# Gate weights awaited later, tokens sent in three batches, and loops with an announced branch in a two-layer graph kernel

## The chip, the cores and the metric

One core of a Trainium2 chip runs the whole program in one launch. The metric is the device time of that launch in microseconds (us), the median of three runs. Traces come from one separately profiled execution; times in them count from the start of its span.

## The reference

1250 nodes of width 768 and 40,000 edges pass two blocks of a graph network. Block 0 is LayerNorm, then a two-layer GAT plus a linear attention, then a small tree of 21 nodes as feed-forward. Block 1 is LayerNorm, then a GCN plus a Performer attention, and then a transformer layer of its own, on which the edit bears:

```
x = x + attention(layer_norm(x, ln1_w), c_attn_w, c_proj_w)      # causal, 12 heads
x_ln = layer_norm(x, ln2_w)
logits = x_ln @ w_g.T                                             # 8 experts
top_vals, top_idx = top_k(logits, 2); probs = softmax over the two
slot = how many earlier (token, choice) pairs chose the same expert; valid if slot < 312
dispatched[e, slot] = x_ln[token]
h = gelu(dispatched @ c_fc[e]);  out[e] = h @ c_proj_e[e]         # 768 -> 3072 -> 768
return x + sum over both choices of probs * out[e, slot]
```

All of it is in float32.

## The kernel before

The kernel is a row of stages ("phases"). In each, every engine has its own program, engines meet through semaphores, and a barrier of all engines ends the stage. GpSimd begins a stage by clearing the semaphores of the one before (L265). Nodes are cut into 10 tiles of 125 rows (`TP`, `NT`). A float32 product is three matmuls of split parts: each operand is a high part (made by ScalarE) and a low part (full minus high, made by VectorE), in `split_product` (L142), whose matmuls all carry L149.

Three stages are touched.

**The first projection stage** (`projection_norms_phase`, L3278) multiplies the Performer's output by a 768 x 768 matrix (L3230), adds it to x (L3243), takes two LayerNorms, writes x and z to memory and turns the normed tile for the next stage. x and z lie in three buffers each, by `t % 3`. SyncE issues all its DMAs in one order: per tile the x store (L3308), the z store when z is made, then a wait for the x store to have landed (L3312), then the fetch of tile t + 3.

**The routing stage** (`projection_route_phase`, L3388) does the same product on the causal attention's output. Per tile VectorE adds z, takes the moments, and makes `centred` and `xn` (L3612, L3616). TensorE turns `xn` (L3468), and multiplies it by the 8 gate columns (`gate_logits`, L3478) two tiles behind the product. GpSimd adds the tile to `out` in memory with an accumulating DMA (L3449), and the z buffer is fetched anew only when that has landed (L3431). TensorE waits at the head of the stage for both weight loads, ln2_w and gate_w (L3491), and for five constants that GpSimd makes (L3492).

Routing goes in two halves of five tiles (`HALVES`). For a half, `choose` (L3545, VectorE) copies the logits out of their one PSUM bank and finds the two best experts by a chain of small dependent steps, `slots` (L3482, TensorE) counts the earlier choices by four matmul instructions a tile, ScalarE takes an exponential (`ratios`, L3518), and `place` (L3576, VectorE) makes the destination rows for choice 0, then choice 1. The bank is given back by the first instruction of `choose`. choose(0) follows VectorE's tile 7, slots(0) TensorE's tile 8, and place(0) VectorE's tile 8. GpSimd sends the first half's rows to the buffer `xbuf` in memory with ten indirect DMAs (L3453), after the last out-add, and waits at the end of the stage until they have landed (L3458). SyncE also loads the first three blocks of expert weights (3 x 1.5 MB, L3435) in this stage.

**The experts' stage** (`experts_phase`, L2836) begins with the second half's ten sends on GpSimd (L2882) and then 20 table sends (L2887). SyncE waits for the ten (L2924) and loads expert 0's tokens (L2916). TensorE turns them (L2978), and runs for each of 8 experts 12 pieces of `hidden` (L2948) and `project` (L2958). Seven experts are in a hardware loop on each engine and the eighth is written out (`per_expert`, L2869). In the loop, `hidden` of the next expert's piece 0 comes ahead of the back edge, as do the turns of y (L3004); `hidden` of piece 1 is the first work after it.

Of the kernel before, what the change touches and what calls it, by code (L numbers as in the profile page):

```python
# [31 lines left out]
TP = 125  # L32
NT = N // TP
D = 768
# [30 lines left out]
HALVES = [(0, 5), (5, NT)]  # L65
# [2770 lines left out]
def experts_phase(p, xn, raw, xbuf, dest, entry, table, out):  # L2836
# [4 lines left out]
    with Phase(p, "experts") as f:  # L2841
# [13 lines left out]
        scattered, entered, slots_in, token_ready, y_ready = (f.sem(s) for s in ("scattered", "entered", "slots_in", "token_ready", "y_ready"))  # L2855
# [58 lines left out]
        def _(sp):  # L2914
# [9 lines left out]
            sp.wait_ge(scattered, 16 * 2 * (HALVES[1][1] - HALVES[1][0]))  # L2924
# [353 lines left out]
def projection_norms_phase(p, yT, x_from, x_to, z_to):  # L3278

    with Phase(p, "proj1") as f:  # L3280
        proj = Projection(f, p, yT, "proj1", range(6))
        norm = TileStats(f)
        x, z, xn = (f.sb(s, [TP, 3, D]) for s in ("x", "z", "xn"))
        w = f.sb("w", [TP, D])
        w_in, z_ready, normed, dve_step = f.sem("ln_w_in"), f.sem("z_ready"), f.sem("normed"), f.sem("dve_step")
        x_in, x_out, z_out = ([f.sem(f"{s}{b}") for b in range(3)] for s in ("x_in", "x_out", "z_out"))
# [11 lines left out]
        def _(sp):  # L3298
            def fetch(t):
                sp.dma_start(x[:, t % 3, :], x_from[t * TP:(t + 1) * TP, :]).then_inc(x_in[t % 3], 16)  # L3300

            proj.load(sp)
            for t in range(3):
                fetch(t)
            sp.dma_start(w[:], p.d["ln1_w"].partition_broadcast(TP)).then_inc(w_in, 16)
            for t in range(NT):
                proj.ring.await_emptied(sp, 0, 2 * t + 1)
                sp.dma_start(x_to[t * TP:(t + 1) * TP, :], x[:, t % 3, :]).then_inc(x_out[t % 3], 16)  # L3308
                sp.wait_ge(z_ready, t + 1)
                sp.dma_start(z_to[t * TP:(t + 1) * TP, :], z[:, t % 3, :]).then_inc(z_out[t % 3], 16)  # L3310
                if t + 3 < NT:
                    sp.wait_ge(x_out[t % 3], 16 * (t // 3 + 1))  # L3312
                    fetch(t + 3)
            for t in range(NT - 3, NT):
                sp.wait_ge(x_out[t % 3], 16 * (t // 3 + 1))
# [37 lines left out]
        def _(dve):  # L3353
# [10 lines left out]
            for t in range(NT):  # L3364
                b = t % 3
                dve.wait_ge(x_in[b], 16 * (t // 3 + 1))
                proj.add(dve, t, x[:, b, :])
                norm.moments(dve, step, t, x[:, b, :])
# [8 lines left out]
                dve.tensor_scalar(z[:, b, :], x[:, b, :], norm.mv[:, t, 0:1], norm.scale[:, t, 0:1],  # L3377
# [10 lines left out]
def projection_route_phase(p, yT, z_from, xn, xbuf, out, dest, entry, moves):  # L3388


    with Phase(p, "proj2") as f:
# [21 lines left out]
        made, gap_ready, ratio_ready, counted, dest_ready, scattered = (  # L3413
            f.sem(s) for s in ("made", "gap_ready", "ratio_ready", "counted", "dest_ready", "scattered"))
        log = f.ring("log", [6], ["dve"] * 2)
        sums = f.ring("sums", [7], ["dve"] * 2)
# [3 lines left out]
        def _(sp):  # L3420
# [18 lines left out]
        def _(pool):  # L3439
# [10 lines left out]
            for c in range(2):  # L3450
                pool.wait_ge(dest_ready, c + 1)
                for t in range(*HALVES[0]):
                    pool.indirect_dma_start(  # L3453
                        xbuf[:, :], bass.IndirectOffsetOnAxis(ap=dest[:, c, t:t + 1], axis=0),
                        xn[:, t, :], None).then_inc(scattered, 16)
            for t in range(NT - 3, NT):
                pool.wait_ge(z_out[t % 3], 16 * (t // 3 + 1))
            pool.wait_ge(scattered, 16 * 2 * (HALVES[0][1] - HALVES[0][0]))  # L3458

        @block.tensor  # L3460
        def _(pe):
# [10 lines left out]
            def gate_logits(t):  # L3472
                g = t // 5
                if t == HALVES[g][0]:
# [7 lines left out]
            def slots(g):  # L3482
                pe.wait_ge(counted, g + 1)
                sums.acquire(pe, 0, g)
                for t in range(*HALVES[g]):
# [17 lines left out]
            gate_logits(NT - 1)  # L3503
            slots(1)

        @block.scalar
        def _(act):
# [10 lines left out]
            def ratios(g):  # L3518
                a, b = HALVES[g]
# [5 lines left out]
            for t in range(NT):  # L3525
# [5 lines left out]
                if t == 7:  # L3531
                    ratios(0)
            copies(NT - 1)
            ratios(1)

        @block.vector
        def _(dve):
# [4 lines left out]
            def flat(a, g):  # L3542
                return a[:, HALVES[g][0]:HALVES[g][1], :].rearrange("p t e -> p (t e)")

            def choose(g):  # L3545
                a, b = HALVES[g]
# [29 lines left out]
            def place(g):  # L3576
                a, b = HALVES[g]
# [28 lines left out]
            dve.wait_ge(w_in, 32)  # L3606
            for t in range(NT):
# [12 lines left out]
                if t == 7:  # L3620
                    choose(0)
                if t == 8:
                    place(0)
            dve.wait_ge(normed, NT)
            choose(1)
            place(1)


def build(nc, d, out):
    with ExitStack() as ctx:  # L3630
# [58 lines left out]
        dest, entry = hold("dest", [TP, 2, NT], I32), hold("entry", [TP, 2, NT, 2], I32)  # L3689
        raw = hold("experts_raw", [128, RS, RAW], top=True)  # L3690
        xn = hold("xn_3", [TP, NT, D], top=True)
        projection_route_phase(p, yT, z_saved, xn, xbuf, out, dest, entry,
                               moves=[(raw[:, c, :], d["experts"][c, :, :]) for c in range(RS)])
        drop(yT)
        experts_phase(p, xn, raw, xbuf, dest, entry, table, out)
# [66 lines left out]
```

## Time and profile before

| | us |
|---|---|
| median of 3 runs (lowest to highest) | 4312.02 (4310.61 to 4313.27) |
| the profiled execution | 4310.39 |
| its span | 4308.7 |
| TensorE busy (share) | 3691.1 (86%) |
| VectorE busy | 2168.8 (50%) |
| ScalarE busy | 1620.9 (38%) |
| GpSimd busy | 310.1 (7%) |
| mean granted TensorE clock | 0.925 |

The span reaches from the first to the last instruction. The first projection stage lies at 2389 to 2493, the routing stage at 3041 to 3187, and the experts' stage from there to the end. [...] Busy shares are means over all stages; which wait ends last has to be read stage by stage.

### The profile page before, as it was taken

The numbers are of one execution on the slowest core, as the hardware profiler recorded it, in microseconds if no ns is written. First come the engines' busy times: TensorE is split into PE (matmuls) and PEld (weight loads), VectorE is DVE, ScalarE is ACT, GpSimd is POOL, SyncE is SP. The second block draws the span as 40 slices with busy tenths as digits, with TensorE's granted clock in tenths as the row PEclk, the third lists the DMA queues.
The fourth block names the chain that finished last, engine by engine and source line by source line (L and its number), as shares of the span: only waits on it lengthen the run. The fifth ranks groups of instructions, "written<-read, shape, count | busy, mean of one in ns | idle before, by whom it ended". The sixth has DMA issues, their size and how long they took to land. (4 is left out here: it accounts for less than half of the span.)

```text
span 4308.7 us, 62591 instructions
## 1 busy us (share of the span) xinstructions
PE 3691.1 (86%) x22862; PEld 3271.3 (76%) x22862; DVE 2168.8 (50%) x4457; ACT 1620.9 (38%) x3209; POOL 310.1 (7%) x226
## 2 busy tenths in 40 slices
PE   5779788789998597898988879998739999999998
PEld 2367677789998486876766856666639999999998
DVE  7799233466664754234443624444534444545443
ACT  8442223266664532033333224344213333333332
POOL 1034000100000000100000000000040000000000
PEclk9989898899999787999998889999859999999999
DMA  3033211222220100200000310000444444444442
GB/s 126 1 132 131 96 46 36 104 65 82 95 78 20 59 37 26 96 12 22 11 0 0 115 51 12 12 12 1 122 111 146 151 153 143 160 154 154 159 150 87
DMA packets 114920, 341.28 MB, mean 79 GB/s; under 512 B 39752, under 2 KB 65121, under 8 KB 99326
## 3 DMA queue, kind: packets, MB, share of 16 engines
q1 hardware_dynamic: 104602, 322.39, 21.4%
q0 software_dynamic: 10080, 15.58, 2.1%
q8 instruction: 167, 2.74, 0.3%
q14 instruction: 71, 0.57, 0.0%
HBM read 271.80 MB, written 69.80 MB: 79 GB/s over the span
## 5 line engine op out<-in xcount | busy, mean ns | idle before, releaser
L149 PE MATMUL psC<-experts_xT_hi,experts_fc_hi 128*128 128x312 f32 x1152 | 358.5, 311 | 25.6 <-DVE experts_xT_lo L3094 14.5
L149 PE MATMUL psC<-experts_xT_lo,experts_fc_hi 128*128 128x312 f32 x1152 | 357.2, 310 | 0.0
L149 PE MATMUL psC<-experts_xT_hi,experts_fc_lo 128*128 128x312 f32 x1152 | 356.6, 310 | 0.0
L3065 DVE TENSOR_TENSOR experts_pr_lo<-experts_raw,experts_pr_hi 128x1536 fp32r<-128x1536 f32 x96 | 168.8, 1758 | 265.5 <-ACT experts_pr_hi L3018 265.5
L3018 ACT CAST experts_pr_hi<-experts_raw 128x1536 fp32r<-128x1536 f32 x96 | 142.0, 1479 | 298.1 <-PE psB L149 298.1
L149 PEld LDWEIGHTS psC<-experts_xT_hi,experts_fc_hi 128*128 128x128 f32 x1152 | 220.6, 192 | 28.7 <-DVE experts_xT_lo L3094 16.1
L3024 ACT ACTIVATE experts_h<-psC 128x312 f32<-128x312 f32 x192 | 82.9, 432 | 406.8 <-PE psC L149 406.7
L149 PEld LDWEIGHTS psC<-experts_xT_hi,experts_fc_lo 128*128 128x128 f32 x1152 | 221.3, 192 | 0.0
L149 PEld LDWEIGHTS psC<-experts_xT_lo,experts_fc_hi 128*128 128x128 f32 x1152 | 220.6, 192 | 0.0
L3065 DVE TENSOR_TENSOR experts_fc_lo<-experts_raw,experts_fc_hi 128x1536 fp32r<-128x1536 f32 x96 | 168.7, 1757 | 49.3 <-ACT experts_fc_hi L3015 45.7
L149 PE MATMUL psA<-gat_e_hi,gat_h_hi 125*128 125x250 f32 x600 | 168.4, 281 | 25.5 <-DVE gat_e_lo L1600 25.5
L149 PE MATMUL psA<-experts_hT_hi,experts_pr_hi 128*128 128x312 f32 x576 | 177.0, 307 | 0.0
L149 PE MATMUL psA<-experts_hT_lo,experts_pr_hi 128*128 128x312 f32 x576 | 176.0, 306 | 0.0
L149 PE MATMUL psA<-experts_hT_hi,experts_pr_lo 128*128 128x312 f32 x576 | 175.9, 305 | 0.0
L149 PE MATMUL psB<-experts_hT_lo,experts_pr_hi 128*128 128x312 f32 x576 | 175.7, 305 | 0.0
L149 PE MATMUL psB<-experts_hT_hi,experts_pr_lo 128*128 128x312 f32 x576 | 175.4, 305 | 0.0
L149 PE MATMUL psB<-experts_hT_hi,experts_pr_hi 128*128 128x312 f32 x576 | 175.3, 304 | 0.0
L149 PE MATMUL psA<-gat_e_lo,gat_h_hi 125*128 125x250 f32 x600 | 168.4, 281 | 0.0
L149 PE MATMUL psA<-gat_e_hi,gat_h_lo 125*128 125x250 f32 x600 | 167.8, 280 | 0.0
L3080 DVE CAST experts_hT_hi<-experts_h 128x624 fp32r<-128x624 f32 x96 | 46.5, 485 | 225.7 <-ACT experts_h L3024 225.7
L3015 ACT CAST experts_fc_hi<-experts_raw 128x1536 fp32r<-128x1536 f32 x96 | 141.5, 1474 | 22.1 <-SPq L2923 18.4
L149 PE MATMUL psC<-xT_hi,causal_w_hi 128*128 128x500 f32 (+1 forms) x324 | 125.5, 387 | 23.8 <-DVE causal_w_lo L184 17.5
(584 smaller groups left out, 10820.0 us busy)
## 6 DMA issues: line engine op xcount, KB each, us to landing
experts_raw<-in_experts SPq DMA_DIRECT2D x96, 1536.0 KB, 6.6
gat_at<-AT_saved SPq DMA_DIRECT2D x20, 610.4 KB
h_hi_saved<-heads_h_hi SPq DMA_DIRECT2D x20, 500.0 KB
h_lo_saved<-heads_h_lo SPq DMA_DIRECT2D x20, 500.0 KB
gat_h_hi<-h_hi_saved SPq DMA_DIRECT2D x16, 625.0 KB
gat_h_lo<-h_lo_saved SPq DMA_DIRECT2D x16, 625.0 KB
x<-in_x SPq DMA_DIRECT2D x20, 375.0 KB
xbuf<-adj_zeros SPq DMA_DIRECT2D x24, 312.0 KB
```

Of the source, the lines that this page charges most:

```text
L149: mm = pe.matmul(out, a[k][x], b[k][y], start=(first and k == 0 and m == 0), stop=(last and k == n - 1 and m == 2))
L3015: act.copy(fc[0][:, (c + n) % 2, :, :], fc_raw(c + n)).then_inc(fc_hi_ready, 1)
L3018: act.copy(pr[0][:, (c + n) % 2, :, :], pr_raw(c + n)).then_inc(pr_hi_ready, 1)
L3024: work.give(act.activation(h[:, c % 2, b, :], work.bank(u)[:, 0:CAP], ACT.Gelu), u)
L3065: dve.tensor_tensor(out, full, high.bitcast(F32), ALU.subtract).then_inc(ready, 1)
L3080: dve.tensor_copy(hT[0][:, s, :, :], h[:, s, :, :]).then_inc(h_hi_ready, 1)
```

## The change

In the first projection stage x gets a fourth buffer, the LayerNorm weights are loaded ahead of the first three x tiles, and the fetch of tile t + 3 moves ahead of the z store and waits for the x store of tile t - 1.

In the routing stage the LayerNorm weights' load moves ahead of the z fetches; the gate weights get a semaphore of their own, which TensorE awaits at tile 2, with the constants. The tiles are routed in batches of 4, 3 and 3. choose(0), place(0) and slots(0) move to tiles 5, 6 and 6, choose(1) to tile 8, and place(1), slots(1) and all of batch 2 behind the last tile. GpSimd issues batch 0's sends after the out-add of tile 7 and the rest at the end of the stage. Nobody waits for them there: their semaphore `sent` outlives the stage, and SyncE waits for all 20 ahead of the x load.

In the experts' stage the ten sends are gone, and the four engines' loops are built with `hint_back_edge=True`: the first instruction of each iteration announces the branch that closes the loop.

```diff
-HALVES = [(0, 5), (5, NT)]
+BATCHES = [(0, 4), (4, 7), (7, NT)]
@@ experts_phase
-            with eng.Fori(0, E - 1) as e:
+            with p.nc.Fori(0, E - 1, engines=bass.OrderedEngineSet([eng.engine]), hint_back_edge=True) as e:
...
-            for c in range(2):
-                for t in range(*HALVES[1]):
-                    pool.indirect_dma_start(
-                        xbuf[:, :], bass.IndirectOffsetOnAxis(ap=dest[:, c, t:t + 1], axis=0),
-                        xn[:, t, :], None).then_inc(scattered, 16)
...
-            sp.wait_ge(scattered, 16 * 2 * (HALVES[1][1] - HALVES[1][0]))
+            sp.wait_ge(sent, 16 * 2 * NT)
@@ projection_norms_phase
             proj.load(sp)
+            sp.dma_start(w[:], p.d["ln1_w"].partition_broadcast(TP)).then_inc(w_in, 16)
             for t in range(3):
                 fetch(t)
-            sp.dma_start(w[:], p.d["ln1_w"].partition_broadcast(TP)).then_inc(w_in, 16)
             for t in range(NT):
                 proj.ring.await_emptied(sp, 0, 2 * t + 1)
-                sp.dma_start(x_to[t * TP:(t + 1) * TP, :], x[:, t % 3, :]).then_inc(x_out[t % 3], 16)
+                sp.dma_start(x_to[t * TP:(t + 1) * TP, :], x[:, t % 4, :]).then_inc(x_out[t % 4], 16)
+                if t + 3 < NT:
+                    if t:
+                        sp.wait_ge(x_out[(t - 1) % 4], 16 * ((t - 1) // 4 + 1))
+                    fetch(t + 3)
                 sp.wait_ge(z_ready, t + 1)
                 sp.dma_start(z_to[t * TP:(t + 1) * TP, :], z[:, t % 3, :]).then_inc(z_out[t % 3], 16)
-                if t + 3 < NT:
-                    sp.wait_ge(x_out[t % 3], 16 * (t // 3 + 1))
-                    fetch(t + 3)
@@ projection_route_phase, sync
             proj.load(sp)
+            sp.dma_start(w[:], p.d["ln2_w"].partition_broadcast(TP)).then_inc(w_in, 16)
             for t in range(3):
                 fetch(t)
-            sp.dma_start(w[:], p.d["ln2_w"].partition_broadcast(TP)).then_inc(w_in, 16)
-            sp.dma_start(wg[:], p.d["gate_w"].rearrange("p (k n) -> p k n", k=KC)).then_inc(w_in, 16)
+            sp.dma_start(wg[:], p.d["gate_w"].rearrange("p (k n) -> p k n", k=KC)).then_inc(wg_in, 16)
@@ gpsimd
+            def send(g):
+                for c in range(2):
+                    pool.wait_ge(dest_ready, 2 * g + c + 1)
+                    for t in range(*BATCHES[g]):
+                        pool.indirect_dma_start(
+                            xbuf[:, :], bass.IndirectOffsetOnAxis(ap=dest[:, c, t:t + 1], axis=0),
+                            xn[:, t, :], None).then_inc(sent, 16)
+
             for t in range(NT):
                 proj.ring.await_emptied(pool, 0, 2 * t + 1)
                 pool.dma_start(out[t * TP:(t + 1) * TP, :], z[:, t % 3, :], accum_op=ALU.add).then_inc(z_out[t % 3], 16)
-            (ten sends of HALVES[0])
+                if t == 7:
+                    send(0)
+            send(1)
+            send(2)
             for t in range(NT - 3, NT):
                 pool.wait_ge(z_out[t % 3], 16 * (t // 3 + 1))
-            pool.wait_ge(scattered, 16 * 2 * (HALVES[0][1] - HALVES[0][0]))
@@ tensor
-            pe.wait_ge(w_in, 32)
-            pe.wait_ge(made, 5)
             for t in range(NT):
                 proj.product(pe, t)
                 if t:
                     turn(t - 1)
+                if t == 2:
+                    pe.wait_ge(wg_in, 16)
+                    pe.wait_ge(made, 5)
                 if t >= 2:
                     gate_logits(t - 2)
-                if t == 8:
+                if t == 6:
                     slots(0)
+            slots(1)
             gate_logits(NT - 2)
             turn(NT - 1)
             gate_logits(NT - 1)
-            slots(1)
+            slots(2)
@@ scalar
-                if t == 7:
+                if t == 6:
                     ratios(0)
+            ratios(1)
             copies(NT - 1)
-            ratios(1)
+            ratios(2)
@@ vector
-            dve.wait_ge(w_in, 32)
+            dve.wait_ge(w_in, 16)
...
-                if t == 7:
+                if t == 5:
                     choose(0)
+                if t == 6:
+                    place(0)
                 if t == 8:
-                    place(0)
+                    choose(1)
             dve.wait_ge(normed, NT)
-            choose(1)
             place(1)
+            choose(2)
+            place(2)
```

In the diff, a line in brackets stands for the five-line loop of L3450 to L3455, which the new `send` replaces.

## Rows read from the trace of the kernel before

**Rows 1.** TensorE's waits, 2600 us to the end: total, times, longest.

```profile
PE psC L2978 <- DMA experts_x<-xbuf: 55.6, 1, 55.6
PE psA L149 <- DMA proj_wg<-in_gate_w: 22.7, 1, 22.7
PE psC L149 <- issue: 11.1, 6, 2.1
```

**Rows 2.** Timeline, head of the routing stage: start, us, engine, operation, [idle before <- releaser].

```profile
3045.59 5.95 SPq L3428 DMA_DIRECT2D proj_wg<-in_gate_w  x1
3051.80 0.96 DVE L3225 TENSOR_TENSOR proj_w_lo<-proj_w_raw,proj_w_hi 128x768 fp32r<-128x768 f32 x1 [0.40 <-ACT proj_w_hi L3211]
3062.51 0.68 PE L149 MATMUL psA<-proj_w_hi,proj_y_hi 128*125 128x384 f32 x1 [22.66 <-DMA proj_wg<-in_gate_w]
3071.45 0.56 DVE L3248 TENSOR_TENSOR proj_z<-psA,proj_z 125x384 f32<-125x384 f32 x1 [2.49 <-PE psA L149]
```

**Rows 3.** First projection stage: timeline, SyncE's waits, one stretch with DMA share and GB/s.

```profile
2397.30 2.89 DVE L3225 TENSOR_TENSOR proj_w_lo<-proj_w_raw,proj_w_hi 128x768 fp32r<-128x768 f32 x3 [1.03 <-ACT proj_w_hi L3211]
2405.04 0.56 DVE L3248 TENSOR_TENSOR proj_x<-psA,proj_x 125x384 f32<-125x384 f32 x1 [2.68 <-PE psA L149]
...
SPq L3300 <- DMA out<-proj_x: 48.6, 7, 8.5
...
2398.00:2492.00 94.00, 73.34 (x411) 71.18 (x411) 62.99 (x142) 19.59 (x42) 0.00 (x0) 0.88 0.32 126
```

**Rows 4.** Timeline of TensorE, tiles 6 to 9; one stretch with granted clock behind POOL.

```profile
3117.91 0.80 PE L3468 MATMUL psB<-ident,xn 125*128 125x125 f32 x6
3126.29 0.80 PE L3468 MATMUL psB<-ident,xn 125*128 125x125 f32 x6
3131.24 2.69 PE L3478 MATMUL psC<-proj_wg,proj_xT 128*125 128x8 f32 x12 [4.15 <-DVE proj_logits L3551]
3142.72 0.80 PE L3468 MATMUL psB<-ident,xn 125*128 125x125 f32 x6
3156.31 0.80 PE L3468 MATMUL psB<-ident,xn 125*128 125x125 f32 x6
...
3147.00:3152.00 5.00, 5.00 (x18) 5.00 (x18) 3.79 (x26) 0.00 (x0) 0.00 (x0) 0.50 0.17 32
```

**Rows 5.** Timeline and chain of waits, from the last xn to expert 0's tokens.

```profile
3159.97 0.62 DVE L3616 TENSOR_SCALAR xn<-proj_centred,proj_scale 125x768 f32<-125x768 f32 x1
3165.51 0.20 DVE L3551 COPY proj_logits<-psC 125x40 f32<-125x40 f32 x1 [4.92 <-PE psC L3478]
3172.37 1.18 POOL L3453 DMA_INDIRECT xbuf<-xn,dest  x1 [0.30 <-issue]
3173.92 0.57 PE L3488 MATMUL psC<-proj_earlier,ones 125*125 125x8 f32 x2
3177.85 0.17 DVE L3595 CAST dest<-proj_tmp 125x5 int32<-125x5 f32 x1
3190.63 1.23 POOL L2882 DMA_INDIRECT xbuf<-xn,dest  x1 [17.07 <-issue]
3192.38 1.75 DVE L3065 TENSOR_TENSOR experts_fc_lo<-experts_raw,experts_fc_hi 128x1536 fp32r<-128x1536 f32 x1
...
3204.42 15.90 DMA xbuf<-xn,dest
3220.33 9.68 DMA experts_x<-xbuf
```

**Rows 6.** Chain of waits at two expert boundaries; the instruction queue over one iteration, 3378 to 3511.

```profile
3366.92 6.96 PE psC L149 x36
3377.47 5.43 PE psC L149 x36
4167.36 5.43 PE psC L149 x36
4174.75 5.17 PE psC L149 x36
...
q8 instruction: 8, 0.13, 0.4%
```

More of the change, by code:

```diff
@@ L2833, with experts_phase @@
 RAW = KC * HW + HW // 128 * D
-def experts_phase(p, xn, raw, xbuf, dest, entry, table, out):
+def experts_phase(p, raw, xbuf, dest, entry, table, out, sent):
     with Phase(p, "experts") as f:
@@ L2854, in experts_phase @@
         slots, token = f.sb("slots", [CT, E * 3, 2], I32), f.sb("token", [CT, E * 3], I32)
-        scattered, entered, slots_in, token_ready, y_ready = (f.sem(s) for s in ("scattered", "entered", "slots_in", "token_ready", "y_ready"))
+        entered, slots_in, token_ready, y_ready = (f.sem(s) for s in ("entered", "slots_in", "token_ready", "y_ready"))
         x_in, y_out = f.sem("x_in"), f.sem("y_out")
@@ L3282, in projection_norms_phase @@
         norm = TileStats(f)
-        x, z, xn = (f.sb(s, [TP, 3, D]) for s in ("x", "z", "xn"))
+        x = f.sb("x", [TP, 4, D])
+        z, xn = (f.sb(s, [TP, 3, D]) for s in ("z", "xn"))
         w = f.sb("w", [TP, D])
         w_in, z_ready, normed, dve_step = f.sem("ln_w_in"), f.sem("z_ready"), f.sem("normed"), f.sem("dve_step")
-        x_in, x_out, z_out = ([f.sem(f"{s}{b}") for b in range(3)] for s in ("x_in", "x_out", "z_out"))
+        x_in, x_out, z_out = ([f.sem(f"{s}{b}") for b in range(4)] for s in ("x_in", "x_out", "z_out"))
         hi_ready = f.sem("hi_ready")
@@ L3299, in fetch @@
             def fetch(t):
[L3300 removed]
+                sp.dma_start(x[:, t % 4, :], x_from[t * TP:(t + 1) * TP, :]).then_inc(x_in[t % 4], 16)
             proj.load(sp)
+            sp.dma_start(w[:], p.d["ln1_w"].partition_broadcast(TP)).then_inc(w_in, 16)
             for t in range(3):
                 fetch(t)
[L3305 removed]
             for t in range(NT):
                 proj.ring.await_emptied(sp, 0, 2 * t + 1)
[L3308 removed]
+                sp.dma_start(x_to[t * TP:(t + 1) * TP, :], x[:, t % 4, :]).then_inc(x_out[t % 4], 16)
[3 more added lines that the diff above has]
+                    fetch(t + 3)
                 sp.wait_ge(z_ready, t + 1)
                 sp.dma_start(z_to[t * TP:(t + 1) * TP, :], z[:, t % 3, :]).then_inc(z_out[t % 3], 16)
[L3311 to L3313 removed]
+            for t in range(NT - 4, NT):
+                sp.wait_ge(x_out[t % 4], 16 * (t // 4 + 1))
             for t in range(NT - 3, NT):
[L3315 removed]
                 sp.wait_ge(z_out[t % 3], 16 * (t // 3 + 1))
@@ L3364, in _ @@
             for t in range(NT):
[L3365 to L3368, printed above, removed]
+                a, b = t % 4, t % 3
+                dve.wait_ge(x_in[a], 16 * (t // 4 + 1))
+                proj.add(dve, t, x[:, a, :])
+                norm.moments(dve, step, t, x[:, a, :])
                 if t:
@@ L3385, in _, with projection_route_phase @@
             turned.await_emptied(dve, 0, 2 * NT - 1)
-def projection_route_phase(p, yT, z_from, xn, xbuf, out, dest, entry, moves):
+def projection_route_phase(p, yT, z_from, xn, xbuf, out, dest, entry, sent, moves):
     with Phase(p, "proj2") as f:
@@ L3412, in projection_route_phase @@
         slot, valid, row, trash, tmp = col("slot"), col("valid"), col("row"), col("trash"), col("tmp")
[L3413 to L3416, printed above, removed]
+        made, gap_ready, ratio_ready, counted, dest_ready, wg_in = (
+            f.sem(s) for s in ("made", "gap_ready", "ratio_ready", "counted", "dest_ready", "wg_in"))
+        log = f.ring("log", [6], ["dve"] * len(BATCHES))
+        sums = f.ring("sums", [7], ["dve"] * len(BATCHES))
         block = f.block()
@@ L3472, in gate_logits @@
             def gate_logits(t):
-                g = t // 5
-                if t == HALVES[g][0]:
+                g = next(g for g, (a, b) in enumerate(BATCHES) if t < b)
+                if t == BATCHES[g][0]:
                     log.acquire(pe, 0, g)
@@ L3484, in slots @@
                 sums.acquire(pe, 0, g)
-                for t in range(*HALVES[g]):
+                for t in range(*BATCHES[g]):
                     o = sums.bank(g)[0:TP, t * E:(t + 1) * E]
@@ L3518, in ratios @@
             def ratios(g):
-                a, b = HALVES[g]
+                a, b = BATCHES[g]
                 act.wait_ge(gap_ready, g + 1)
@@ L3542, in flat @@
             def flat(a, g):
-                return a[:, HALVES[g][0]:HALVES[g][1], :].rearrange("p t e -> p (t e)")
+                return a[:, BATCHES[g][0]:BATCHES[g][1], :].rearrange("p t e -> p (t e)")
             def choose(g):
-                a, b = HALVES[g]
+                a, b = BATCHES[g]
                 n = b - a
@@ L3576, in place @@
             def place(g):
-                a, b = HALVES[g]
+                a, b = BATCHES[g]
                 dve.wait_ge(ratio_ready, g + 1)
@@ L3689, in build @@
         dest, entry = hold("dest", [TP, 2, NT], I32), hold("entry", [TP, 2, NT, 2], I32)
+        sent = ctx.enter_context(nc.semaphore("sent"))
         raw = hold("experts_raw", [128, RS, RAW], top=True)
         xn = hold("xn_3", [TP, NT, D], top=True)
-        projection_route_phase(p, yT, z_saved, xn, xbuf, out, dest, entry,
+        projection_route_phase(p, yT, z_saved, xn, xbuf, out, dest, entry, sent,
                                moves=[(raw[:, c, :], d["experts"][c, :, :]) for c in range(RS)])
         drop(yT)
-        experts_phase(p, xn, raw, xbuf, dest, entry, table, out)
+        experts_phase(p, raw, xbuf, dest, entry, table, out, sent)
 def blocks_of(w, n):
```

8 lines of the change are left out of this document (1 added, 7 removed).

## The prediction

> **What bounds the kernel now.** The page says TensorE is busy 86% of the span, and its chain of waits is TensorE's expert products almost throughout. That names the engine, not what this edit is worth, so the waits of TensorE from 2600 us to the end come first [rows 1]. Four of them lie in the edited code: 22.7 us once, for the gate weights' load; 55.6 us once, for expert 0's tokens; 11.1 us in six waits that end with no releaser ("issue"), in the experts' loop; and one of 4.15 us for the logits' bank [rows 4]. The reader is then to see, engine by engine, what follows each wait. Everything else in the experts is back-to-back matmuls and moves only as a block.
>
> **Part 1, the first projection stage (x in four buffers, its fetch ahead of the z store, LayerNorm weights loaded first).** VectorE and SyncE do wait there: SyncE 48.6 us in seven waits for the x store before it may fetch the next x [rows 3]. But over the 94 us from 2398 to 2492 the DMA engines are at a share of 0.32 at 126 GB/s, 32% in each slice. 0.32 is about 5 of 16 engines, and they never rest. The stage moves 31 transfers of 125 rows x 3 KB (384,000 bytes): ten x in, ten x out, ten z out and the broadcast weights, 11.9 MB; at the 131 GB/s of a full slice that is 91 us. The stage ends when the last store lands, so a deeper buffer only fills the gaps: 94 - 91 = 3 us at most. I take half, 1.5 us (0 to 3).
> [...]
>
> **Part 2, the gate weights awaited later.** Before, TensorE starts the first product at 3062.51, when the gate weights (issued at 3045.59) have landed [rows 2]. Without that wait it follows VectorE's w_lo blocks, of which the last starts at 3051.80 and takes 0.96: 3052.8. How long from there? The twin stage shows the same start with no such wait: last w_lo at 2400.2 (2397.30 + 2.89), second half of tile 0 added at 2405.04 [rows 3], so 4.85 us. Product 0 then ends at 3052.8 + 4.85 = 3057.6 instead of 3071.45 [rows 2]: 13.8 us earlier.
> What is late next? z of tile 0 now queues behind the ln weights. The last weight block had landed by about 3051; two transfers at 384,000 / 131 GB/s = 2.9 us each put z at 3056.8, just inside 3057.6. The gate weights stay last of five small-engine transfers, 3062 as before, and are wanted only after product 2, about 3071. The five constants of GpSimd are ready by 3055. So the gain is 13.8, 11 if z is 3 us late, 14.5 at best.
>
> **Part 3, batches of 4, 3, 3 instead of 5, 5, up to tile 9.** In steady state a tile takes TensorE 8.3 us (turn rows 3117.91 and 3126.29 [rows 4]). At tile 7 the logits of tile 5 need the bank that VectorE frees only in choose(0), after its own tile 7: TensorE idles 4.15 us. The clock then shows 0.50: twelve logit matmuls take 2.69 instead of 1.4, and product 8 ends at 3142.72 where 3126.29 + 8.3 = 3134.6 was due. That is 8.1 us lost. Now choose(0) follows tile 5 and the bank is wanted after product 6: VectorE reaches it 5 us after product 5, TensorE 10 us after it. The wait goes, all 8.1. For the later bank change (tile 7) the same holds with choose(1) after tile 8. slots(0) at tile 6 needs choose(0) finished: 9.1 us after product 5 against TensorE's 10.2, a margin of only 1.1 us. The slots still cost what they cost at tile 8: 13.6 us from 3142.72 to 3156.31, half of it at clock 0.50 [rows 4], after some 3.5 us of narrow matmuls. I keep that slow stretch, moved to tile 6, with 16 matmuls instead of 20: 13.2, so 0.3 us less. Sum 8.4 us (4.2, the idle alone, to 11, with no slow stretch).
> Tile 9's xn thus ends at 3160.6 - 13.8 - 8.4 = 3138.4. GpSimd's eight sends of batch 0 come after out-add 7: 8 x 1.48 = 11.9 us [rows 5], during which out-adds 8 and 9 are queued behind them. Nobody waits for those but the stage's end. z of tile 9 is fetched before the sends begin. So they cost nothing; without that cover it would be one transfer, about 3 us.
>
> **Part 4, from the last xn to expert 0's tokens.** Count from the end of xn of tile 9, 3160.6 [rows 5].
> Before: logits 9 at +4.9; slots(1) end at 3174.5, +13.9; last destination at 3178.0, +17.4. But the stage also waits for the first ten sends to land, and only 36 semaphore clears later does GpSimd start the second ten, at 3190.63, +30.0. The last is issued at 3204.42 (+43.8), lands 15.9 later (+59.7), the x load takes 9.7: +69.4.
> After: TensorE has turn 8, logits 7, slots(1) and logits 8 between product 9 and turn 9, about 5.8 us of narrow work against 4.3 for xn 9. So logits 9 come 1.5 us later: +6.4. place(1) (4.5 us of VectorE steps) fits below that. choose(2), 4.1 us (4.6 before, two adds fewer): +10.5. slots(2), 12 matmuls at the 4.4/20 us each of before: 2.7, +13.2. Destinations of c = 0 1.9 later, +15.1, of c = 1 +16.7. GpSimd issues batch 1 from +3 to +12, then three sends from +15.2 and three from +19.7; the last starts at +22.7. No barrier lies ahead of them. Landing: before, ten sends in 14 us landed 15.9 after the last was issued, with table sends right behind; the first ten landed within 14.8 (the barrier at 3187.2). Here the last six come after a pause, and the table sends start only some 4 us behind. I take 13 (8 to 18): +35.7; with the same x load +45.4. Gain 69.4 - 45.4 = 24.0 us. It is 15 if sends of two batches drain in series, 30 at best. ScalarE's and VectorE's first expert weights take 7 us after the barrier (about +25), so they are ready at +32, hidden under the load. What would be late next is they, if tokens came by +32. The table sends follow 3.4 us after the barrier as before and are wanted an expert later.
>
> **Part 5, the announced branch.** TensorE waits on "issue" exactly six times, 11.1 us, and the loop takes its back edge six times. The waits stand between hidden(e, 0) and hidden(e, 1). From the chain [rows 6]: 3366.92 to 3377.47 is 10.6 us; the last expert, reached by falling through, has 4167.36 to 4174.75, 7.4 us. Over the six the excess is 15.8 us: 11.1 idle, the rest slower matmuls around it. Per iteration the instruction queue moves eight or nine packets [rows 6], so the body is fetched anew each time and its first page is missing at the branch. If the page is fetched ahead, the idle goes except about 0.1 us a branch: 10.5; of the slower matmuls I give back one: 11.5 us (0 if the announcement does nothing, 15.8 if a back edge costs no more than falling through). On ScalarE and VectorE the rows show no such wait, so nothing there.
> [...]
>
> **Sum**, against the profiled execution's own 4310.39: - 1.5 - 13.8 - 8.4 - 24.0 - 11.5 = - 59.2, so 4251.2. The median of the runs is 1.6 above it (4312.02): 4253.
>
> **Rivals.**
> *The announcement does nothing.* For: nothing in this trace shows one at work; the other loops have none. Against: the stall is of the kind it is meant for. Time: 4253 + 11.5 = 4264.5.
> *The last sends are bound by the DMA's drain, not by their issue.* For: the second ten took 29.7 us from first issue to landing, twice their 14.9 us of issue. Against: 6 + 6 sends are now spread over 20 us, and eight have gone before. If twelve drain at that pace, 2.97 us each, from +3: 36 us, +39, and table sends mix in to +43: 7 us more, 4260.
> *The first projection is paced by TensorE after all.* SyncE's 48.6 us would be the limit and the stage would run at 7 us a tile: 12 us more, 4241. The DMA share speaks against it.
> *Slower: the announcement disturbs the stream of pages.* TensorE's body spans eight or nine pages; if the early fetch of the first evicts pages still wanted, each page stalls like a back edge, 1.85 us. Over seven iterations with some 60 pages that is 111 us: 4264.5 + 111 = 4375. It decides from 48/1.85 = 26 stalled pages on, four an iteration. Against: today no page within the body stalls.
>
> **How the numbers follow.** Forecast 0.63, announcement without effect 0.18, drain 0.11, TensorE-paced projection 0.04, slower 0.04. The parts' bounds together (3 of part 2, 3 to 4 of part 3, 8 of part 4, 4 to 11 of part 5) give 4242 to 4266 for the likeliest cases; with the first two rivals and some of their overlap 4270. Faster by over 0.2% (8.6 us, what a measurement can tell) 0.95, within it 0.01, slower 0.04.
>
> **What would show it.** Part 1: DMA share still 0.32 throughout, the stage's length within 3 us. Part 2: first product within 1 us of the first w_lo, half 2 of tile 0 added near 16.5 us after the stage's first load. Part 3: no wait on the logits' bank; one slow stretch, after tile 6. Part 4: x load issued about 36 us after the last xn, TensorE's wait near 32 instead of 55.6. Part 5: no "issue" waits at the six boundaries. The forecast is wrong if boundaries keep 1.6 to 2.1 us, if z of tile 0 is awaited, or if the tokens' load starts over 43 us after the last xn.

## The result and the profile after

The changed kernel takes 4236.8 us (median of four runs, 4232.7 to 4247.7) against 4312.65 before; the ratio is 0.9828, with a 95% interval of 0.9809 to 0.9848. The profiled execution took 4239.0 us. The forecast, 4253 with a range from 4242 to 4270, had the sign right, and each of the five parts gained, but the gain was 76 us and not 59: the time lies below the range.

Runs of one kernel differ here by some 15 us either way: over all comparisons the kernel before ranged from 4298.3 to 4328.1. The traces show where a good part of that comes from. The first projection stage, ahead of which nothing was edited, starts between 2384.4 and 2402 us. So the terms below are read from the lengths of stages and of stretches between named instructions, which repeat far better: most to about half a microsecond, the third and fourth of the table to a few.

| stretch, us | before | after | gain | forecast |
|---|---|---|---|---|
| first projection stage | 104.1 | 101.6 | 2.5 | 1.5 |
| routing stage's start to tile 0's add | 30.8 | 16.5 | 14.3 | 13.8 |
| from there to the last xn | 88.6 | 76.5 | 12.1 | 8.4 |
| last xn to expert 0's tokens landed | 69.5 | 42.7 | 26.8 | 24.0 |
| first expert product to the end | 1072.1 | 1054.2 | 17.9 | 11.5 |
| the rest (not edited) | | | -2.2 | 0 |
| sum, profile to profile | 4310.4 | 4239.0 | 71.4 | 59.2 |

The first fence is TensorE's waits in the profile after, from 2600 us on (total, times, longest), the answer to [rows 1].

```profile
PE psC L2973 <- DMA experts_x<-xbuf: 31.4, 1, 31.4
PE psA L149 <- DVE proj_w_lo L3220: 7.6, 4, 6.6
PE psC L3492 <- DVE proj_earlier L3577: 4.3, 1, 4.3
```

The 55.6 us are 31.4. The gate weights' 22.7 have become 7.6 in four waits for VectorE's w_lo blocks, which is what the first product was said to follow. The line with "issue" is gone. The logits' bank is waited for by nobody; what is left in that stage is the wait for batch 2's choose, as there was one for the second half's.

The timeline of TensorE after, against [rows 2, 4]: the first products, then the turns of tiles 5, 6 and 7 with what stands between them.

```profile
3052.42 0.44 PE L149 MATMUL psA<-proj_w_hi,proj_y_hi 128*125 128x384 f32 x1 [0.60 <-DVE proj_w_lo L3220]
...
3102.81 0.80 PE L3473 MATMUL psB<-ident,xn 125*128 125x125 f32 x6
3103.45 1.38 PE L3483 MATMUL psC<-proj_wg,proj_xT 128*125 128x8 f32 x12
3104.68 0.36 PE L3492 MATMUL psC<-proj_count,proj_before 125*125 125x8 f32 x2
...
3112.94 0.80 PE L3473 MATMUL psB<-ident,xn 125*128 125x125 f32 x6
3121.23 0.80 PE L3473 MATMUL psB<-ident,xn 125*128 125x125 f32 x6
```

Twelve logit matmuls take 1.38 us where [rows 4] has 2.69. TensorE's tile 6 to tile 7 (the turns at 3102.81 and 3112.94), with the slots between them, takes 10.13 us; the row of before, tile 8 to tile 9, took 13.59. The granted clock is 1.00 through all of it:

```profile
3104.00:3108.00 4.00, 4.00 (x33) 4.00 (x33) 3.79 (x11) 1.82 (x4) 0.83 (x1) 1.00 0.63 158
3108.00:3112.00 4.00, 4.00 (x24) 3.98 (x23) 3.55 (x19) 0.45 (x2) 0.00 (x0) 1.00 0.50 128
```

(columns as in [rows 3]: stretch, length, busy us of TensorE, its weight loads, VectorE, ScalarE and GpSimd, then the granted clock (1.00 is full speed), DMA share, GB/s.)

The end of the routing stage after, for [rows 5]: last xn, logits, last destination, last send, and then what comes 12 us later.

```profile
3133.28 0.62 DVE L3624 TENSOR_SCALAR xn<-proj_centred,proj_scale 125x768 f32<-125x768 f32 x1
3138.55 0.18 DVE L3559 COPY proj_logits<-psC 125x24 f32<-125x24 f32 x1
3148.44 0.17 DVE L3603 CAST dest<-proj_tmp 125x3 int32<-125x3 f32 x1
3154.79 1.19 POOL L3451 DMA_INDIRECT xbuf<-xn,dest  x1 [0.30 <-issue]
3168.68 1.47 ACT L3010 CAST experts_fc_hi<-experts_raw 128x1536 fp32r<-128x1536 f32 x1 [26.70 <-SPq L2918]
3171.76 1.24 POOL L2882 DMA_INDIRECT slot_table<-entry,dest  x1 [15.78 <-issue]
...
3168.75 7.76 DMA experts_x<-xbuf
```

SyncE's load of the tokens starts at 3168.75, 34.85 us after the last xn (59.7 before), and ScalarE's first expert weight starts in the same tenth of a microsecond. So the tokens' load was released by the stage's end itself, not by the sends' semaphore behind it. That was no step of the forecast; an experiment below takes it up.

The boundary between experts in the chain of waits after, for [rows 6]: 3444.12 to 3451.51 is 7.39 us, as little as falling through costs. Four of the six boundaries are like it; the other two, as the first one shown, have a slow block ahead of the back edge and take 8.9.

```profile
3312.61 6.96 PE psC L149 x36
3321.53 5.17 PE psC L149 x36
...
3444.12 5.43 PE psC L149 x36
3451.51 5.17 PE psC L149 x36
...
q8 instruction: 113, 1.85, 0.2%
```

The instruction queue moves 113 packets in the whole program. The page of before has 167; the difference, 54, is six times nine. From the first back edge to the end of the last iteration it moved none in the profile after (3319 to 4101), against 54 in the six iterations before (3373 to 4172): here the announced loop was not fetched anew at all.

The loop's own line shows the announcement at work, in the rows of TensorE's sequencer (shortest, median and longest in ns). Three rows of after, then the one of before, which has no row for the announcement:

```profile
L2871 PEldq BRANCH_PREFETCH_HINT  x7: 31/31/55, 3187.4 to 3971.3; - x7
L2871 PEldq FUSED_REGOPS  x7: 50/50/50, 3187.5 to 3971.5; - x7
L2871 PEldq COMPARE_BRANCH  x7: 88/228/243, 3319.5 to 4101.0; - x7
...
L2871 PEldq COMPARE_BRANCH  x7: 83/3590/3810, 3373.8 to 4172.7; - x7
```

The announcement stands once in each of the seven iterations, and it is the first instruction there: at the first back edge the branch starts at 3319.5, the announcement at 3319.9, the iteration's register operation at 3320.0. SyncE, ScalarE and VectorE have it seven times too. The branch takes a median of 0.23 us on TensorE's sequencer with it, where it took 3.59; the shortest of each seven is the last one, which falls through. In the first of the long ones (3373.8 to 3377.3) one packet of the instruction queue moves.

### The profile page after: what moved, and what is told of

It reads as the page before. It is cut to its first block and busy times, and to the rows that moved or that the text cites. A ratio compares the mean times of both kernels' runs of the same rounds, so it can differ in the third digit from the quotient of the medians.

```text
span 4237.3 us, 62668 instructions
## 1 busy us (share of the span) xinstructions
PE 3678.7 (87%) x22862; PEld 3257.9 (77%) x22862; DVE 2176.5 (51%) x4499; ACT 1620.0 (38%) x3210; POOL 308.4 (7%) x226
## 5 line engine op out<-in xcount | busy, mean ns | idle before, releaser
L149 PE MATMUL psC<-xT_hi,causal_w_hi 128*128 128x500 f32 (+1 forms) x324 | 125.4, 387 | 26.8 <-DVE causal_w_lo L184 20.6
```

The costliest lines, as they stand in the source:

```text
L149: mm = pe.matmul(out, a[k][x], b[k][y], start=(first and k == 0 and m == 0), stop=(last and k == n - 1 and m == 2))
```

## The experiments

All are compared with the kernel before or with the changed kernel by the stretches of the table.

**The announced branch alone, and the change without it.** The first is the kernel before with this one line, the second the changed kernel with it taken out:

```diff
-            with eng.Fori(0, E - 1) as e:
+            with p.nc.Fori(0, E - 1, engines=bass.OrderedEngineSet([eng.engine]), hint_back_edge=True) as e:
```

> The kernel before with nothing changed but the announced branch in the experts' four loops. The experts' stage of the profiled execution is 17.9 us shorter with the whole change, 6.4 more than forecast. Theory A: all of it is the announcement's, the six idles (11.1 us) and the slower matmuls around them: 4312 becomes about 4295, and the instruction queue moves no pages between the first and the last iteration. Rival B: the announcement gives the idles alone and the rest is the clock's luck of one execution: about 4301. Rival C: no effect without the other edits: 4312.

> The changed kernel without the announced branch. Theory A: 4237 + 17 = 4254, six idles of 1.6 to 2.1 us back, and slow matmuls beside some of them. Rival B: 4248. Here and in the hint-only run the same sum has to come out if the parts add.

Measured: 4296.0 us alone (before 4310.9 beside it; ratio 0.9967, 0.9954 to 0.9981), and 4256.9 without it. By the stretch: first expert product to the end takes 1054.1 us with the announcement alone and 1070.3 in the changed kernel without it. All eight other profiles of kernels with it show 1052.2 to 1055.0, all four others without it 1072.1 to 1072.7. So it gives 16 to 18 us, the parts add, and theory A stands but for the 0.85 us named below. This is where: the chain of waits of the changed kernel without the announcement, two boundaries.

```profile
3304.90 6.97 PE psC L149 x36
3315.44 5.43 PE psC L149 x36
3326.03 5.17 PE psC L149 x36
...
3571.72 5.44 PE psC L149 x36
3580.76 5.43 PE psC L149 x36
3591.34 5.17 PE psC L149 x36
```

And of the kernel before with the announcement alone:

```profile
3491.76 5.43 PE psC L149 x36
3499.16 5.17 PE psC L149 x36
...
q8 instruction: 113, 1.85, 0.2%
```

The idle is 10.2 us in six (11.1 before). But the block behind each back edge takes 5.43 us instead of 5.17 even at its mildest, and in the profile of before twice about 6.97. Summed over the six boundaries of the profile before against the one after: from the block ahead of the edge to the one behind it 60.1 us against 47.5, and from that one to the next 66.6 against 62.0. That is 12.7 + 4.6 = 17.3, of which 11.1 is idle: beside each microsecond idle TensorE lost another half in slow matmuls around it. Not all of the slow matmuls go: falling through costs 7.39, six times that is 44.3, and the boundaries after still take 47.5. Another 0.85 is expert 0's first 72 matmuls, 12.08 us against 12.93; they stand ahead of any back edge, and over the profiles with all their records they take 11.9 to 13.2 with the announcement or without it.

**The announcement on TensorE alone.**

```diff
+            hint = eng.engine == mybir.EngineType.PE
-            with p.nc.Fori(..., hint_back_edge=True) as e:
+            with p.nc.Fori(..., hint_back_edge=hint) as e:
```

> The changed kernel with the branch announced on TensorE's loop alone, and not on ScalarE's, VectorE's and SyncE's. Theory A (their bodies are short and never stall): the same 4237 within the spread of runs. Rival: the other engines' back edges cost time that the matmuls wait for, some 0.5 us an iteration: 4240 to 4241, with ScalarE or VectorE late behind the boundary.

Measured: 4240.4 (4237.8 to 4243.8), stretch 1053.8. Theory A: the other three engines' announcements give nothing that can be seen. Without them their branches take 40 to 69 ns in this run, TensorE's, announced, 228 in the median.

**The announcement in the six-pair loops too.**

```diff
-            with pe.Fori(0, PAIRS) as i:
+            with p.nc.Fori(0, PAIRS, engines=bass.OrderedEngineSet([pe.engine]), hint_back_edge=True) as i:
```

(and so for the other engines and the Performer's loop.)

> The changed kernel with the branch announced in the six-pair loops of the linear attention and the Performer too, on all their engines. If their back edges stall TensorE as the experts' did, five or so edges in each loop at 1.85 us give 10 to 18 us, 4220 to 4227. If TensorE is covered there by other waits (the trace of before shows its waits at these boundaries as waits for VectorE's w_lo, 33.2 us in six), nothing: 4237.

Measured: 4244.6 (4239.3 to 4248.8), no gain. The instruction queue moves 113 packets in all, as without these announcements: there was no fetch to save. The linear attention's waits by name, for VectorE's w_lo, are 33.5 us in six, as they were (33.2 before).

**The wait for the logits' bank put back, and taken away by other means.** In the changed kernel choose(0) and place(0) one tile later, slots(0) at TensorE's tile 7:

```diff
-                if t == 5:
+                if t == 6:
                     choose(0)
-                if t == 6:
+                if t == 7:
                     place(0)
```

> The changed kernel with the wait for the logits' bank put back: choose(0) follows VectorE's tile 6 (not 5), place(0) tile 7, slots(0) TensorE's tile 7. Theory A (the slow clock of before came from the idle of TensorE, not from the narrow matmuls of the slots): an idle of about 4.2 us returns at tile 6, and with it the clock at 0.50 for the product behind it and again after the slots: 9 to 12 us in the stage. Rival B (the slots' narrow matmuls alone bring the clock down, and the changed kernel escaped by the place of its slots): 4 to 5 us, the idle alone, with the slow stretch after the slots only.

In the kernel before, halves of six and four:

```diff
-HALVES = [(0, 5), (5, NT)]
+HALVES = [(0, 6), (6, NT)]
```

> The kernel before with halves of six and four tiles and nothing else, so that the logits' bank is wanted one tile later and TensorE does not idle there; slots(0) stay at tile 8, with 24 narrow matmuls. Theory A: both slow stretches go, xn of tile 9 ends 8.1 + about 2.5 us earlier; the second half has one tile less (about 0.4 + 0.9 us less) but twelve sends ahead of the barrier and eight behind it. Time 4312 - 13 = about 4299. Rival B: the stretch after the slots stays, tile 9 only 6 to 8 us earlier, 4304.

Measured: the wait put back gives 4249.0 and 84.1 us from tile 0's add to the last xn, 7.6 more than the changed kernel. The timeline of TensorE shows the idle of 4.48 us, the slow logits behind it and the next turn after 16.2 us instead of 8.3:

```profile
3109.49 0.81 PE L3473 MATMUL psB<-ident,xn 125*128 125x125 f32 x6
3114.78 2.69 PE L3483 MATMUL psC<-proj_wg,proj_xT 128*125 128x8 f32 x12 [4.48 <-DVE proj_logits L3559]
3125.70 0.80 PE L3473 MATMUL psB<-ident,xn 125*128 125x125 f32 x6
3135.73 0.80 PE L3473 MATMUL psB<-ident,xn 125*128 125x125 f32 x6
```

So an idle of 4.5 us costs 7.9, as the forecast's 8.1 had it. The four profiles of kernels that route in halves of five have the same wait, and there its price varies: idles of 3.6, 3.9, 4.15 and 5.3 us cost 5.4, 7.0, 8.1 and 8.8. But the slots that follow, between 3125.70 and 3135.73, came through without a slow stretch (10.03 us). Theory A had both, rival B had the slots slow; neither holds in full. Halves of six and four took 4302.0 (before 4308.9 beside it): no wait, and 79.7 us instead of 88.6, but 12.86 us for tile 8 to 9, some 1.9 of it slow, though no idle stood ahead of it. So a slow stretch can follow the narrow matmuls without an idle, and does not always.

**The slots' matmuls doubled.**

```diff
-                for t in range(*BATCHES[g]):
+                for t in list(range(*BATCHES[g])) * (2 if g == 0 else 1):
```

> The changed kernel with batch 0's slot matmuls done twice (32 instructions of 8 columns instead of 16, the same result). With 16, tile 6 to tile 7 took TensorE 10.13 us in five profiles and 11.60 in two; with 20 (the kernel before, and with the announced branch) 13.59 and 10.47; with 24, 12.86. Theory A (the narrow matmuls bring the clock down, the more surely the more there are): 10.13 + 1.76 for the added ones and 2 to 4 us of slow product: 14 to 16 us. Rival B (chance, not the number): 11.9 or so.

Measured: 13.42 us, which is 1.5 over the 11.9 of a full clock; 4239.4 in all. Between the two theories: slow for a while, but no more than kernels with half as many. Over all 14 profiles the stretch with the slots was slow in six:

| narrow slot matmuls | us, turn to turn | of it slow |
|---|---|---|
| 16 | 10.0 to 10.1 (five), 11.6 (three) | 0 or 1.5 |
| 20 | 10.4 to 10.5 (three), 13.6 (the profile of before) | 0 or 3.1 |
| 24 | 12.9 | 1.9 |
| 32 | 13.4 | 1.5 |

What decides it in one execution stays open. What is shown is that the 3.1 us in the row of before was the one dear case in four of the same 20 matmuls.

**The last batch's sends in the experts' stage.** In the changed kernel, as the second half's were before:

```diff
             send(1)
-            send(2)
@@ experts_phase, gpsimd
+            for c in range(2):
+                for t in range(*BATCHES[2]):
+                    pool.indirect_dma_start(xbuf[:, :], ..., xn[:, t, :], None).then_inc(sent, 16)
```

> The changed kernel with the last batch's six sends at the head of the experts' stage, as the second half's were. In the changed kernel the stage's barrier opened at 3168.4, 12.4 us after GpSimd's last send was issued, though nobody waits for the sends there. Theory A (the end of a stage waits until GpSimd's DMAs have landed): the barrier then opens only when batch 1 has landed, near 3159, the six sends begin 3.4 us later at 3162, and the tokens' load at about 3184 instead of 3168.8: 13 to 16 us slower. Rival B (the barrier waits for the issue alone): it opens near 3149, the sends are issued from 3153, and the load starts at 3174: 5 us slower.

Measured: 4254.4, and 44.5 us from the last xn to the tokens' load, 9.6 more. Its timeline: GpSimd's last send of the stage, ScalarE's first instruction behind the barrier, the first send there, and the tokens' load.

```profile
3148.31 1.19 POOL L3456 DMA_INDIRECT xbuf<-xn,dest  x1 [0.30 <-issue]
3158.82 1.47 ACT L3015 CAST experts_fc_hi<-experts_raw 128x1536 fp32r<-128x1536 f32 x1 [12.17 <-SPq L2923]
3161.90 1.24 POOL L2882 DMA_INDIRECT xbuf<-xn,dest  x1 [12.41 <-issue]
3182.23 0.33 SPq L2916 DMA_DIRECT2D experts_x<-xbuf  x1
```

GpSimd had issued all by 3149.5, VectorE its last destination by 3153.3, and yet nobody goes on before 3158.6. The DMA engines' last traffic of these sends ends at 3157.1. What GpSimd does meanwhile stands in its sequencer's rows: it has 16 DRAINs at the ends of stages (the row gives the shortest, median and longest in ns). The longest in the changed kernel, then in this one:

```profile
L242 POOLq DRAIN  x16: 34/41/19377, 2.1 to 4234.1; - x16
L242 POOLq DRAIN  x16: 34/41/12218, 2.1 to 4249.1; - x16
```

The first runs from 3148.91 to 3168.28, the second from 3146.20 to 3158.42. Both end 1.4 to 1.6 us after the last packet of the sends, and GpSimd had passed its written waits, those for the out-adds, ahead of them (by 3148.8 and 3146.1), so these are not what held it. The place and moment of the barrier are theory A's: this stage's end waits until GpSimd's DMAs have landed, though the program does not say so. In the stretch the price was less than its 13 to 16 us (the medians differ by 17.6), since the six sends then landed 12.5 us after the last was issued, with the load straight behind. The load itself took 9.1 us here, beside the table sends; in the changed kernel, where the first of these is issued 3 us after it, 7.8 (7.4 to 8.4 over all profiles of that order), and 9.2 to 10.2 in the kernels with the old order. That the table sends make the difference was not tested by itself.

**Parts alone.** The gate weights awaited late and the LayerNorm weights first, in the kernel before; and the first projection stage of the changed kernel, in the kernel before. In the changed kernel, the gate weights awaited at the head again:

```diff
             for t in range(NT):
                 proj.product(pe, t)
                 if t:
                     turn(t - 1)
-                if t == 2:
-                    pe.wait_ge(wg_in, 16)
-                    pe.wait_ge(made, 5)
```

(with both waits ahead of the loop instead.)

> The kernel before with the gate weights and constants awaited at tile 2 and the LayerNorm weights loaded first, nothing else. Theory: from the routing stage's start to the end of tile 0's add 30.8 us become 16.5, and the rest of the stage is as before: 14.3 us. Rival: the later tiles, whose z waits for the out-adds, take part of it back: 8 us or less between the stage's start and the last xn.

> The changed kernel with the gate weights and the constants awaited at the head of the routing stage again. The forecast's part 2: 13.8 us slower, measured in the trace as 14.3. Theory: 4237 + 14 = 4251. Rival: the late start only moves the end of the sends, which the DMA sets, and part of it is hidden: 8 us or less.

> The kernel before with the first projection stage of the changed kernel alone. Theory A (five DMA engines full throughout): the stage's 104.1 us become about 101.6, time 2.5 us less, which the runs' spread hides. Rival: TensorE's pace decides and 12 us go: the stage at 92.

Measured: the late gate alone gives 16.7 us from the stage's start to tile 0's add (14.1 less) and 4294.1 in all; the early gate in the changed kernel 30.9 and 4253.9. Nothing of it is seen to be given back later: from the stage's start to the tokens' load the late gate alone takes 158.0 us, and the projection stage alone, whose gate is as before, 171.9. The projection stage alone takes 101.4 us instead of 104.1, and the whole 4303.9 against 4312.8, a ratio of 0.9986 with an interval of 0.9971 to 1.0002: not told apart from nothing. TensorE's pace (92 us) is refuted by the stage's length. That the traffic limits it is the reading of the DMA share, 0.32 at 126 GB/s before and 0.32 at 130 GB/s in the same stage after (2400 to 2490); no run gave the stage other transfers. The share is a mean over 16 engines; that it is five of them full, as theory A and the forecast read it, was an estimate from 0.32 x 16 = 5.1 and no trace shows it. The changed stage took 104.5 in one profile and 101.4 to 101.9 in nine others; the old one 104.1 to 104.8 in three and 108.9 in one.

**TensorE kept busy ahead of the tokens.**

```diff
+            for _ in range(16):
+                pe.matmul(p.bank[0][:, 0:128], p.ones[:], p.ident[:], start=True, stop=True)
             turn_x(0, range(KC))
```

> The changed kernel with 16 additional 128 x 128 matmuls of constants on TensorE at the head of the experts' stage, while it waits for expert 0's tokens; their output is used by nothing. Theory A (the slow start of expert 0 is the clock at 0.50 after 31 us of idle): from the tokens' landing to the end of the first 72 matmuls, 6.6 + 12.1 us, 2 to 3 us less. Rival B: the clock is not granted on such work, or the turns' waits for VectorE undo it: no change, or the tokens' turns wait behind the added matmuls, up to 1 us more.

Measured: 4236.0 us. The added work takes 6.5 us, all below the load, and it does bring the clock up: the first stretch below, which takes in its end, the 1.9 us of wait and the first turns, has a clock of 1.00. But from 3190 on it is at 0.50 again, while TensorE, in the turns and behind them, is busy for 3.35 us of 5.

```profile
3180.11 6.50 PE L2978 MATMUL psA<-ident,ones 128*128 128x128 f32 x32 [22.39 <-PEq L242]
3188.54 0.76 PE L2973 MATMUL psC<-ident,experts_x 104*128 104x104 f32 x6 [1.93 <-DMA experts_x<-xbuf]
...
3186.00:3189.00 3.00, 1.07 (x11) 0.88 (x10) 0.82 (x1) 0.00 (x0) 2.39 (x3) 1.00 1.11 273
3190.00:3195.00 5.00, 3.35 (x13) 2.07 (x14) 4.55 (x11) 0.00 (x0) 4.09 (x4) 0.50 0.39 113
3195.00:3200.00 5.00, 5.00 (x22) 5.00 (x23) 0.00 (x0) 0.26 (x1) 3.91 (x4) 0.56 0.07 1
```

The turns take 0.3 us less, and the first 72 products 12.7 instead of 12.1, within the 11.9 to 13.2 of all profiles. Rival B: no gain. The higher clock was there and was lost in the turns, which wait for VectorE (0.82 and 0.18 us in the rows, and 1.09 ahead of the first product); no run closed those waits. None of the variants beats the changed kernel beyond the spread of runs.

## Why the forecast was wrong, point by point

All five parts gained. Sizes were wrong, all to the same side, and so were three steps: the slow stretch that was kept, the barrier's moment, and the slower matmuls at the back edges that were given back.

- *First projection:* 2.5 us for 1.5, within its bound of 3.
- *Gate weights:* 14.3 for 13.8. The chain over the twin stage's 4.85 us [rows 3] came out to half a microsecond; z of tile 0 was not awaited.
- *Tiles 7 to 9, missed by 3.7 in this pair of profiles.* The idle with its slow matmuls was sized right for the profile it was read from (8.1 against the 7.9 that putting it back cost). The step that failed is "I keep that slow stretch". The second stretch of [rows 4] was carried over as if it belonged to the slots; it is an event that some executions have, 1.5 us in its usual form, and the profile of before had it at 3.1. The range did name 11 "with no slow stretch", and 12.1 was measured. But this pair flatters the change: the four profiles that route in halves of five take 82.8, 83.2, 86.1 and 88.6 us for this stretch, the last being the one of before, and the seven with the new order 75.9 to 78.5. The means are 85.2 and 77.0, and their difference, 8.2, is what 8.4 had forecast; that it comes so close is in part luck, since slow stretches fall in some profiles of either order.
- *Tokens, missed by 2.8.* Two sizes were too large. Turn 9 was said to wait 1.5 us for the slots' and logits' matmuls at half clock; they ran at a clock of 1.00 (3126 to 3133.9) and logits 9 came 4.65 us after the xn, so the last send starts at +20.9, not +22.7. And the x load, kept at 9.7, is 7.8. The step behind that is wrong in kind: "no barrier lies ahead" and "the barrier (about +25)". The barrier opened at +34.4 (3168.28), since it waits for the sends to land. It did little harm, because it opens about when the load may start anyway (the sends' last packet ended at 3166.7, the load started 2.1 us later), and it may have kept the table sends out of the load's way. Over all eight profiles of this order the load starts 32.5 to 38.5 us after the last xn, 35.0 in the mean, where the forecast had 35.7. The expert weights, said to be ready at +32, were ready only some 7 us behind the barrier, at +41.4 (3175.3), 1.3 us ahead of the tokens and not 13 us. The load still hides them.
- *Announced branch, the largest miss: 17.9 for 11.5.* The failed step is "of the slower matmuls I give back one". [rows 6] had the interval: the excess over falling through was 15.8 us, 11.1 of it idle. In that interval 12.7 went, the idle and 1.6 of slower matmuls, and 3.1 stayed. The larger part lay outside it: the blocks behind each edge were slow as well and gave 4.6, so the slower matmuls gave 6.2 and not 1. The two runs with that line alone changed show that this comes with the announcement (16 to 18 us). The bound itself, 15.8, was short for the same reason, 17.3 being measured. The 0.1 us that the forecast left to each branch is shown by no run: the runs show the branch's own time on the sequencer, 0.23 us in the median, and no "issue" wait of TensorE behind it. The last 0.85 us, expert 0's, are the spread of profiles.
- *The rivals.* The announcement without effect, the drain, the projection at TensorE's pace and the disturbed pages all fell. The branch as it was left TensorE idle for 1.6 to 2.1 us, six times, and 54 packets were fetched in the six iterations; announced, it leaves no such wait, and its loop fetches none (3319 to 4101).
- *The range.* The five bounds were laid together as if misses would fall to both sides. Two of the larger misses, tiles 7 to 9 and the announced branch, share one cause, half-clock matmuls beside idle or narrow stretches, so they erred together; and each term was taken at the careful end. The spread has a part too: by the means over all profiles the five parts sum to some 68 us, which would be 4244 and inside the range, the interval of the ratio allows gains from 66 to 82, and one of the four runs, 4247.7, lies inside the range. What stays when the spread is taken out is above all the announced branch, 6 us.

## What to carry to other kernels

Where TensorE idled for a few microseconds in the middle of dense work, the idle cost one and a half to twice its length in this kernel: 3.6 to 5.3 us cost 5.4 to 8.8 at the logits' bank, 11.1 us cost 17.3 at the back edges. Price the slow matmuls on both sides of it. The experts' loop, for which the instruction queue moved nine packets an iteration, gained 16 to 18 us by having its closing branch announced on TensorE, which sets the pace; on the other engines it gave nothing that could be seen (4240.4 without theirs, 4236.8 with). Read a term from more than one profile where one can be had: one stretch here had 82.8 to 88.6 us in four profiles. The routing stage's end waited for GpSimd's DMAs (it opened 1.6 us after their last packet), so what sends left in flight over it can gain was bounded here by their landing, which the tokens' load needed anyway.

## What the runs showed of the hardware

The announced loop on TensorE needed no instruction fetch from its second iteration on: 167 packets became 113. GpSimd's DRAIN at the end of the routing stage lasted as long as its DMAs were under way: 19.4 us in the changed kernel, where it began ahead of the last four sends and ended 1.6 us after their last packet, against a median of 41 ns over its 16 DRAINs. Six and a half microseconds of 128 x 128 matmuls ahead of real work brought the clock to 1.00, and after 1.9 us of idle and sparse turns (1.07 us busy of 3) it was back at 0.50. And the same 20 narrow matmuls at the same place were followed by a slow stretch in one profile of four.
